# Routing and token statistics rebuilt, and dense projections placed between the small attention products

### What is the reference?

```python
def block(x):
    xn = layernorm(x)
    return x + gated_delta(xn) + experts(xn)

def experts(xn):                       # 8 experts, two of them for each token
    top_vals, top_idx = top_k(softmax(xn @ Wr), 2)          # weights normalised to sum 1
    return sum_e score_e * (relu(xn @ W1[e] + b1[e]) @ W2[e] + b2[e])

def gated_delta(xn):                   # 8 heads, DK = 128, DV = 64
    q, k, v = (silu(causal_conv4(xn @ W)) for W in (Wq, Wk, Wv))
    beta = sigmoid(xn @ Wb)
    g = -exp(A_log) * softplus(xn @ Wa + dt_bias)
    q, k = l2norm(q) * DK ** -0.5, l2norm(k)
    for t in tokens:                   # state S per sequence and head
        S = S * exp(g[t])
        S = S + outer(k[t], (v[t] - k[t] @ S) * beta[t])
        o[t] = q[t] @ S
    return (rmsnorm(o) * norm_w * silu(xn @ Wg)) @ Wo
```

### What was edited?

Routing: the 15 accumulating matmuls after the first that rank a batch become one more, and a scan on VectorE carries the counts; the first batch is taken out of the loop and its slots are placed before the second half of the next batch is normalised. GpSimd scatters straight from a wide table of token numbers; the 8 blank rows per expert go to SyncE as plain DMAs. Expert weights are loaded expert by expert during routing on SyncE's queue, attention weights behind routing's stores on ScalarE's queue. The decay statistics move into 26 expert tiles that are taken out of the loop: two steps a tile on VectorE, the exponentials on ScalarE, six matmuls on TensorE, and one store of them at the end of SyncE's indices. Attention: one half of two dense projections is put between the two halves of the small key products and query products.

```diff
@@ norm_and_route, sync
+            load_rows(0, 0)
             ... small weights ...
+            load_rows(0, 1)
+            load_expert(0)
+            with sp.Fori(1, NI) as i:
+                for par in range(2):
+                    load_rows(i, par)
+                load_expert(i)
+            sp.wait_ge(rest_known, 1)
+            for e in range(E):
+                row = sp.value_load(rest[0:1, e:e + 1], min_val=0, max_val=E * (N + P) - P)
+                sp.dma_start(ids_d[bass.ds(row, P), :], blank[:, :]).then_inc(rest_stored, 16)
@@ norm_and_route, gpsimd
-                    pool.tensor_copy(tok[:, par, :, 0], token[:, bass.ds(TI * i, TI)]).then_inc(idx_copied, 1)
-                    pool.tensor_copy(idx[:, par], where[:, bass.ds(TI * i, TI), :]).then_inc(idx_copied, 1)
-            for e in range(E):
-                pool.indirect_dma_start(ids_d[:, :], bass.IndirectOffsetOnAxis(ap=rest[:, e:e + 1], axis=0), blank[:, :], None).then_inc(rest_stored, 16)
+            for i in range(NI):
+                pool.wait_ge(located, i + 1)
+                for t in range(TI * i, TI * i + TI):
+                    for k in range(2):
+                        pool.indirect_dma_start(ids_d[:, :], bass.IndirectOffsetOnAxis(ap=where[:, t, k:k + 1], axis=0),
+                                                token[:, t:t + WIDE], None).then_inc(scattered[i % 2], 16)
@@ norm_and_route, tensor, rank(i)
-                nc.tensor.matmul(psR[:, 0, 0:TI * E], tri_lt[:, :], mk, start=True, stop=False)
-                for d in range(1, TI):
-                    nc.tensor.matmul(psR[:, 0, d * E:TI * E], ones[:, :], mk[:, 0:(TI - d) * E], start=False, stop=(d == TI - 1))
-                for t in range(TI):
-                    last = nc.tensor.matmul(psR[:, 1, 0:E], ones[:, :], mk[:, t * E:(t + 1) * E], start=(t == 0), stop=(t == TI - 1))
+                nc.tensor.matmul(psR[:, 1, 0:TI * E], ones[:, :], mk, start=True, stop=True)
+                nc.tensor.matmul(psR[:, 0, 0:TI * E], tri_lt[:, :], mk, start=True, stop=True).then_inc(ranked, 1)
@@ experts: sync
-            for tile, source in attention_sources:
-                sp.dma_start(tile, source).then_inc(attention_loaded, 16)
@@ experts: tensor (scalar and vector have a `between` of their own)
+            def between(t):
+                if t == TRIANGLES:
+                    pe.wait_ge(g_step, G_KNOWN)
+                    for tri, bank in ((tri_le, psG[0]), (tri_gt, psG[1])):
+                        nc.tensor.matmul(bank[:, 0:NT * H], tri[:, :], stat[:, :, 1, :], start=True, stop=True).then_inc(sums_ready, 1)
+                ... four sums over the lanes at two later tiles ...
@@ attention, tensor, after_keys
-            def after_keys(f, par, m):
+            def after_keys(f, par, m, nxt):
                 keys(f, par, 0)
+                project_head(f, 4, 0)
                 keys(f, par, 1)
-                project(f, 4)
+                project_head(f, 4, 1)
...
                 queries(f, par, 0)
+                if nxt is not None:
+                    project_head(nxt, 0, 0)
                 queries(f, par, 1)
@@ attention, tensor, scan
                     if c == 0:
+                        norms(m, 3)
                         read_queries(m, 0)
-                        norms(m, 3)
-                        if more:
-                            project_head(f, 0, 0)
                     solve(m, c)
```

More of the change, by code:

```diff
@@ L149, in norm_and_route @@
         top1 = sb("top1", [P, NT]); top2 = sb("top2", [P, NT])
-        taken = sb("taken", [P, E]); region = sb("region", [P, E]); region_i = sb("region_i", [P, E], I32)
-        token = sb("token", [P, NT], I32); tok = sb("tok", [P, 2, TI, WIDE], I32); idx = sb("idx", [P, 2, TI, 2], I32)
-        big = [sb(f"route{i}", [P, NT, E]) for i in range(7)]
+        counted = sb("counted", [P, E, TI + 1]); before = sb("before", [P, E, TI + 1]); carry = sb("carry", [P, E, TI + 1])
+        taken = counted[:, :, 0]
+        region = sb("region", [P, E]); region_i = sb("region_i", [P, E], I32)
+        token = sb("token", [P, NT + WIDE], I32)
+        big = [sb(f"route{i}", [P, NT, E]) for i in range(2)]
         r1 = [sb(f"row{i}", [P, NT]) for i in range(4)]
@@ L157, in norm_and_route @@
         jt = sb("jt", [1, MT]); jcmp = sb("jcmp", [1, MT, E]); jsum = sb("jsum", [1, MT])
-        part = sb("part", [P, 1]); beyond = sb("beyond", [P, E]); rest = sb("rest", [P, E], I32); blank = sb("blank", [P, WIDE], I32)
+        rest = sb("rest", [1, E], I32); blank = sb("blank", [P, WIDE], I32)
         jrow = sb("jrow", [1, MT, E]); room = sb("room", [P, E])
@@ L179, in _, with load_rows, load_expert @@
         def _(sp):
+            (w1, w1_v, w1_loaded), (w2, w2_v, w2_loaded), b1r, b2b = expert_params
+            def load_rows(i, par):
+                g = 2 * i + par
+                sp.wait_ge(xn_made, 4 * g + 4)
+                for l in range(LANES):
+                    sp.dma_start(x_in[CT * l:CT * l + CT, par], x_v[l, bass.ds(g, 1)].rearrange("o t a d -> (o t) a d")).then_inc(x_loaded[par], 16)
+            def load_expert(e):
+                sp.dma_start(w1[:, bass.ds(e, 1)], w1_v[:, bass.ds(e, 1)]).then_inc(w1_loaded, 16)
+                sp.dma_start(w2[:, bass.ds(e, 1)], w2_v[:, bass.ds(e, 1)]).then_inc(w2_loaded, 16)
+            load_rows(0, 0)
             sp.dma_start(w_small[:, :, 0:E], Wr.rearrange("(c p) e -> p c e", p=P)).then_inc(params, 16)
@@ L364, in _ @@
             scale(0, 1)
-            with dve.Fori(1, NI) as i:
+            logits(0, 0)
+            columns(0, 1)
+            normalise(1, 0)
+            logits(0, 1)
+            choose_two(0)
+            scale(1, 0)
+            place_two(0)
+            normalise(1, 1)
+            columns(1, 0)
+            scale(1, 1)
+            with dve.Fori(2, NI) as i:
                 normalise(i, 0)
@@ L391, in _ @@
             tot, tiles_f, end, base, zer8, tmp8 = e8
-            link(V.tensor_copy(part[:, :], token[:, 0:1]))
-            link(V.tensor_scalar(beyond[:, :], taken[:, :], part[:, 0:1], None, ALU.add))
-            V.tensor_copy(rest[:, :], beyond[:, :]).then_inc(rest_known, 1)
+            V.tensor_copy(rest[0:1, :], counted[0:1, :, 0]).then_inc(rest_known, 1)
             link(V.tensor_tensor(gap[:, :], top2[:, :], top1[:, :], op=ALU.subtract))
             gap_at = n[0]
-            link(V.tensor_tensor(tot[:, :], taken[:, :], region[:, :], op=ALU.subtract))
+            link(V.tensor_tensor(tot[:, :], taken, region[:, :], op=ALU.subtract))
             link(V.tensor_scalar(tot[:, :], tot[:, :], float(P - 1), None, ALU.add))
@@ L426, in _ @@
             link(V.tensor_tensor(wtop[:, :, 1], weight[:, :], second[:, :], op=ALU.mult))
[L428 to L452, removed]
+            counts["gap"] = gap_at
         @block.scalar
@@ L548, in _, with experts @@
             rank(NI - 1)
-            pe.wait_ge(step, counts["g"])
-            for dst, tri in ((psR[:, 0], tri_le), (psR[:, 1], tri_gt)):
-                nc.tensor.matmul(dst[:, 0:NT * H], tri[:, :], stat[:, :, 1, :], start=True, stop=True).then_inc(mm_step, 1)
-            for l, dst in enumerate((psL[:, 0], psL[:, 1], psT[:, 0, 0], psT[:, 0, 1])):
-                r = slice(CT * l, CT * l + CT)
-                nc.tensor.matmul(dst[:, 0:NT * H], ones[r, :], stat[r, :, 1, :], start=True, stop=True, tile_position=(CT * l, 0)).then_inc(mm_step, 1)
-def experts(nc, keep, dims, expert_params, xn_d, ids_d, yg_d, attention_sources, attention_loaded):
+def experts(nc, keep, dims, expert_params, xn_d, ids_d, yg_d, stats, stat_d):
     B, T, N, NT, NG, MT = dims
@@ L562, in experts @@
     last_row = E * (N + P) - P
+    tri_gt, ones = keep["tri_gt"], keep["ones"]
+    lg, stat, expa, dtb, tri_le = (stats[n] for n in ("lg", "stat", "expa", "dtb", "tri_le"))
+    PEEL = 14
+    AB_STEP, G_KNOWN, G_STEPS = 3, 27, 30
+    TRIANGLES, LANES_01, LANES_23 = 20, 22, 24
     with ExitStack() as ctx:
@@ L577, in experts @@
         w1s = sb("w1s", [P, 2, DC, HID]); hT = sb("hT", [P, 2, HC, P]); y = sb("y", [P, 2, D])
-        psX, psHT, psY = pair("psX"), pair("psHT"), pair("psY")
+        psX, psHT, psY, psG = pair("psX"), pair("psHT"), pair("psY"), pair("psG")
+        a_in, u, s1, s2, acc, ab, pos = (sb("stats_" + n, [P, NT, H]) for n in ("a_in", "u", "s1", "s2", "acc", "ab", "pos"))
+        g_step, exps_done, sums_ready, sums_read, stat_stored = (sem(n) for n in ("g_step", "exps_done", "sums_ready", "sums_read", "stat_stored"))
         ids_loaded = [sem(f"ids_loaded{i}") for i in range(2)]
@@ L597, in after, with steps @@
             return (q + 1, 0) if par else (q, 1)
-        def steps(eng, step):
+        def steps(eng, step, between=None):
             step(None, (0, 0), None)
@@ L604, in steps @@
             step((1, 0), (1, 1), (0, 1))
-            with eng.Fori(1, MT // 2 - 1) as i:
+            for i in range(1, PEEL):
+                for tile in ((i, 1), (i + 1, 0)):
```

(99 more changed lines are left out.)

122 lines of the change are left out of this document (55 added, 67 removed).

### What does the profiler show before the change?

The page is one execution under the profiler, slowest core; times in us unless marked ns, Lnnn a source line. Parts: engine busy times, 40 slices in busy tenths (PEclk is TensorE's granted clock), DMA queues, the critical chain, the costliest instruction groups (busy, mean ns, idle before and its releaser), DMA issues.

```text
span 2576.1 us, 93822 instructions
## 1 busy us (share of the span) xinstructions
PE 2182.4 (85%) x36541; PEld 1541.4 (60%) x36542; DVE 1901.0 (74%) x3913; ACT 1302.8 (51%) x3667; POOL 1139.2 (44%) x1146
## 2 busy tenths in 40 slices
PE   4651999999996888898988989888898888888886
PEld 4540999999982556465554645555455564545545
DVE  5664233223226989999899999988899898899995
ACT  0001344444334666656566566665656665565663
POOL 3774444444443244362543526334262443625333
PEclk9997999999998999999999999998999999999998
DMA  5565222222220000101001010010101001010000
GB/s 172 196 233 172 68 72 71 72 73 73 69 67 28 21 22 26 45 15 33 23 25 34 14 45 23 25 34 15 45 18 31 23 26 37 11 45 23 25 23 23
DMA packets 105643, 135.04 MB, mean 52 GB/s; under 512 B 39360, under 2 KB 78816, under 8 KB 105056
## 3 DMA queue, kind: packets, MB, share of 16 engines
q0 software_dynamic: 23552, 61.38, 7.7%
q1 hardware_dynamic: 62448, 40.55, 5.9%
q10 hardware_dynamic: 19312, 28.33, 3.1%
HBM read 76.18 MB, written 54.00 MB: 51 GB/s over the span
## 4 chain that ended last, share of the span: by engine, by line
PE 30%; DVE 20%; issue 9%; ACT 7%; DMA 2%; SPq 2%; DVEq 0%; ACTq 0%; PEldq 0%
PE att_psA L999 10%; DVE att_cv L1461 8%; PE att_psC L999 5%; DVE att_S L1575 3%; DVE att_lane_t L1545 3%; DVE att_lanes L1547 2%; PE att_psC L1082 2%; PE att_psS L1159 2%; PE att_psC L1105 2%; PE att_psA L1042 2%; PE att_psS L1013 1%; DVE att_O L1583 1%; ACT att_t L1342 1%; SPq L940 1%; PE att_psS L1124 1%
## 5 line engine op out<-in xcount | busy, mean ns | idle before, releaser
L1461 DVE SCALAR_TENSOR_TENSOR att_cv<-att_psA,att_cw,att_cv 128x508 f32<-128x508 f32 (+2 forms) x660 | 479.0, 737 | 7.6
L1795 POOL TENSOR_TENSOR att_Sd<-att_S,att_mst 128x1024 f32<-128x1024 f32 x128 | 242.9, 1903 | 459.3 <-DVE att_S L1575 436.2
L999 PE MATMUL att_psA<-att_xt,att_wqkv 128*128 128x512 f32 x880 | 431.3, 623 | 16.7 <-DMA att_xt<-xn_cols 12.4
L734 PE MATMUL moe_psHT<-moe_xT,moe_w1s 128*128 128x128 f32 x2176 | 268.1, 277 | 0.0
L999 PEld LDWEIGHTS att_psA<-att_xt,att_wqkv 128*128 128x128 f32 x880 | 157.3, 194 | 184.9 <-issue 156.9
L701 DVE TENSOR_TENSOR moe_y<-moe_psY,moe_b2b 128x256 f32<-128x256 f32 x136 | 57.7, 425 | 272.9 <-PE moe_psY L744 272.9
L744 PE MATMUL moe_psY<-moe_w,moe_hT 128*128 x1088 | 258.1, 380 | 0.0
L675 ACT ACTIVATE moe_hT<-moe_psHT,moe_b1T 128x128 f32<-128x128 f32 x544 | 155.5, 369 | 201.7 <-PE moe_psHT L734 201.7
L734 PEld LDWEIGHTS moe_psHT<-moe_xT,moe_w1s 128*128 128x128 f32 x2176 | 256.7, 194 | 0.2
L1461 DVE SCALAR_TENSOR_TENSOR att_cv<-att_psC,att_cw,att_cv 128x508 f32<-128x508 f32 (+2 forms) x300 | 214.3, 735 | 0.6
L744 PEld LDWEIGHTS moe_psY<-moe_w,moe_hT 128*128 128x128 f32 x1088 | 197.2, 191 | 21.4
(11 more groups left out here) (247 smaller groups left out, 4385.4 us busy)
## 6 DMA issues: line engine op xcount, KB each, us to landing
expert_out<-moe_y POOLq DMA_DIRECT2D x136, 128.0 KB, 2.0
route_x_in<-in_L_attn_x_dram SPq DMA_DIRECT2D x64, 128.0 KB
xn_rows<-route_xn ACTq DMA_DIRECT2D x16, 512.0 KB, 3.7
xn_cols<-route_xnT ACTq DMA_DIRECT2D x16, 512.0 KB, 3.8
moe_w<-in_L_ffn_W_dram ACTq DMA_DIRECT2D x2, 4096.0 KB, 24.2
att_xt<-xn_cols SPq DMA_DIRECT2D x16, 512.0 KB, 4.3
att_xr<-in_L_attn_x_dram SPq DMA_DIRECT2D x64, 128.0 KB, 2.7
out_dram<-att_xr SPq DMA_DIRECT2D x256, 32.0 KB
```

What stands on the lines that cost most here:

```text
L734: last = nc.tensor.matmul(psHT[par][:, c * P:(c + 1) * P], w1s[:, par, d, c * P:(c + 1) * P], xT[:, par, d], start=(d == 0), stop=(d == DC ...
L999: last = MM(pair_bank(m, j)[:, h, :], wqkv[:, c, (2 * j + h) * P:(2 * j + h + 1) * P], xt[:, c, :], start=(c == 0), stop=(c == DC - 1))
L1461: last = V.scalar_tensor_tensor(out=late, in0=by_lane(pair_bank(m, j)[:, h, :])[:, :, 0:LT - d], scalar=cw[:, 2 * j + h, TAPS - 1 - d:TAPS ...
L1795: G.tensor_tensor(new, old, bc(mst[:, par, c, 4:4 + LANES, hs], 3, DV), op=ALU.mult).then_inc(s["sd_done" if two else "sd_half"], 1)
```

### How long did it take before?

| what | before |
|---|---|
| median of 3 runs | 2582.22 us (2581.97 to 2591.17) |
| profiled execution, its own time | 2577.89 us |
| its span | 2576.1 us |
| mean granted TensorE clock | 0.973 |
| busy share: TensorE / VectorE / ScalarE / GpSimd | 85% / 74% / 51% / 44% |
| chain that ended last: PE / DVE / issue / ACT | 30% / 20% / 9% / 7% |
| GpSimd instructions at 20 to 40 us, at 40 to 60 us | 0, 16 |

### Did it help?

The kernel now needs 1.9% less time.

The kernel takes 2531.72 us after the change (median of 9 runs, 2524.38 to 2537.13), against 2580.93 us before (10 runs, 2570.87 to 2591.17). The ratio is 0.9811 with a 95% interval of 0.9793 to 0.9829: 49 us less.

The account below looks back on a forecast made before the run. It took GpSimd as last before the experts, TensorE as filling the expert stage, and VectorE as over 90% busy in attention. 2582 - 32 - 5 + 6 - 11 = 2540 us, 8 in 10 within 2515 to 2565.

Parts of the forecast that it names:

- two terms in the experts: Expert stage: a smoother start gains near 5 us; six products moved there cost near 6 us on TensorE.
- Routing, 32 us forecast: Before the experts: GpSimd, last to finish, starts near 32 us and ends near 195; experts begin near 205, 32 us gained.
- 5 us a batch: Routing: VectorE no longer waits 5 us a batch for the ranking; first batch of slots known about 10 us sooner.
- The statistics, forecast to leave the way: End of routing: token statistics end just before GpSimd does and leave the way along with it; no separate size.
- The forecast cost was 6: Expert stage: TensorE fills it, so the six products moved there cost near 6 us back.
- A smoother start of the experts, 5 us forecast: Start of experts: SyncE no longer queues ten attention loads ahead of their indices; near 5 us gained.
- Attention, 11 us forecast: Attention: dense work fills TensorE's 2.42 us issue gap between small query products; 0.7 us a group, 11 us in all.
- the danger: Attention: elimination starts 2 us later in 16 groups; with 20 us more in experts, near 2600 us; slower 0.04.

### Why was the prediction right, and where it was not?

The forecast was 2540 us and the time is 2531.72; it said 42 us less, and 49 were measured. The main cause is that the experts begin 33.8 us sooner, mostly because VectorE hardly waits any more for the ranking matmuls of each batch (37.8 us before, 1.3 after) and GpSimd has no blanks to write. Some of the closeness is luck: two terms in the experts were each too small and opposite in sign, and attention's came from another place than the one named. Its terms:

**Routing, 32 us forecast, 33.8 measured, by a partly wrong path.** The experts begin at 203.7 instead of 237.5 us. GpSimd issues 128 scatters of 1.26 us, and the changed kernel lets it begin 12.8 us sooner (42.9 to 30.1; 10 were forecast), spend 5.0 us less from the first to the last of them (173.8 to 168.8; 12 forecast), issue no blanks behind them (10.1 us, as forecast), and be followed by 4.8 us instead of 10.8 (not forecast at all). The forecast said that GpSimd was last and that the statistics ended just before it. In fact their 2 MB store went out 0.14 us behind GpSimd's last blank, landed 7.4 us later, at 234.3, and the last blank landed beside it, at 234.1, after 7.3 us where the seven others took 2.3. With the blanks back in the changed kernel, where no such store stands, the last blank took 2.2 us; so the 5 us of the shorter end are the store's, as far as the traces of one execution each can tell. With the blanks moved and nothing else, GpSimd ended ten microseconds sooner and the experts began only 1.3 us sooner, held by the store. Two chains of nearly equal length stood before the experts, and the change shortened both: VectorE's, which the statistics closed, and GpSimd's. Only then do the blanks count in full: putting them back in the changed kernel delayed the experts by 9.8 us.

What shortened VectorE's chain is above all the ranking. With the 16 ranking matmuls back in the changed kernel VectorE knew the last batch 33.7 us later, which is nearly all of the 34.3 us that the change had won there; the experts began at 216.9 us and the kernel took 2547.2 us, 15 more. TensorE's matmuls stand in VectorE's chain of each batch (38.0 us of wait in all), and at 21.4 us a batch VectorE starves GpSimd, which needs 20.2. The forecast had this as "5 us a batch" and used it for the first batch alone; the rest of GpSimd's waits it put down to its copies and its waits between batches. Ranking (13.2 us of the experts' start) and blanks (9.8) leave 10.8 of the 33.8 us; that they come from the first batch being placed ahead of the next one's second half and from the dropped copies was not tried apart.

**The statistics, forecast to leave the way.** With them back at the end of routing and all else changed, the kernel took 2525.97 us: the experts still began at 201.9, since VectorE's routing ends at 164.7 us now and not at 199.7, and the expert stage was 9.3 us shorter. So in this kernel their move gains nothing at the start and costs those 9.3 in the expert stage; for the whole kernel the loss is 6 us by the medians and 3 by the ratios, within the noise. The forecast cost was 6, for the six products on TensorE, and left out what else stands in the 26 tiles (two steps a tile on VectorE); how the 9.3 us divide was not tried. The move would have been needed only if VectorE had stayed as slow as before.

**A smoother start of the experts, 5 us forecast, 10 to 13 measured.** The third tile is turned (transposed on TensorE) 11.2 us behind the first index load instead of 21.1, and the fourth 15.0 instead of 27.7. The index loads no longer queue behind ten loads of attention weights, whose issues held SyncE to 250.6 us. The DMA engines are also freer (busy 0.13 of the first 10 us instead of 0.72), and the first tile is turned after 5.3 us instead of 9.1. And TensorE, which stood less, runs the 16 first-layer products of the third tile in 1.95 us instead of 3.62; the granted clock around them was 1.00 after (213 to 223 us) and 0.63 before (257 to 267 us). How the gain divides between these three was only read from the traces and not tried apart. The two terms add up: 12.7 us won by the fourth tile and 9.3 lost to the statistics are the 3.4 us by which the expert stage got shorter.

**Attention, 11 us forecast, 9 in the two traces at like clock, 18 to 22 in timed runs.** The size was near for the traces and low for the timed runs, and the place was wrong. The forecast took the gain from a gap of 2.42 us at issue between the small query products, and named as the danger that the second half of the key products would come 2 us later in each group. With the key products alone put back in one piece the kernel took 2551.8 us, as much as with both put back (2549.6): the gain hangs on the projection between the key products, and the one between the query products brings nothing by itself. (Whether the first would gain as much without the second was not run.) TensorE's part of one group, first before, then after:

```profile
1030.82 2.39 PE L1042 MATMUL att_psA<-att_kT 128*32 128x32 f32 x256 [1.15 <-ACT att_kT L1294]
...
1035.46 2.84 PE L999 MATMUL att_psC<-att_xt,att_wqkv 128*128 128x512 f32 x6 [1.19 <-issue]
1038.13 1.89 PE L1159 MATMUL att_psS<-att_wo,att_oT 128*128 128x256 f32 x8
```

```profile
994.42 1.30 PE L1128 MATMUL att_psA<-att_kT 128*32 128x32 f32 x128 [1.14 <-ACT att_kT L1381]
995.68 1.96 PE L1085 MATMUL att_psC<-att_xt,att_wqkv 128*128 128x512 f32 x4
997.57 1.46 PE L1128 MATMUL att_psA<-att_kT 128*32 128x32 f32 x128
...
1000.78 1.89 PE L1245 MATMUL att_psS<-att_wo,att_oT 128*128 128x256 f32 x8
```

From the first key product to the output product (L1159, now L1245) it was 7.31 us and is 6.36: the gap at issue, here 1.19 us, is filled. VectorE's waits in the steady part of attention (870 to 2520 us before, 835 to 2477 after; us in all, times, longest) say who needed that, first before, then after:

```profile
DVE att_Y L1513 <- PE att_psA L1042: 19.2, 13, 1.8
DVE att_xr L1618 <- PE att_psS L1159: 13.0, 14, 0.9
DVE att_cv L1456 <- ACT att_cv L1270: 11.3, 8, 1.8
DVE att_cv L1456 <- ACT att_cv L1282: 10.4, 5, 3.1
DVE att_S L1575 <- PE att_psS L1124: 5.6, 10, 1.3
```

```profile
DVE att_Y L1600 <- PE att_psA L1128: 20.3, 15, 1.7
DVE att_S L1662 <- PE att_psS L1210: 19.9, 17, 2.5
...
DVE att_cv L1543 <- ACT att_cv L1369: 1.4, 2, 1.1
DVE att_xr L1705 <- PE att_psS L1245: 0.3, 1, 0.3
```

VectorE adds the output product to the residual rows inside its elimination, and its order is fixed: it waited 0.93 us for it in each of 14 groups, 13.0 us, and waits 0.3 us in all now; with the key products in one piece it waited 12.9 again. Its waits for ScalarE's first tap, 21.7 us, fall to 1.4. Its wait for the key products themselves did not grow (19.2 and 20.3 us), which was the feared cost: the second half of them had stood behind a gap anyway, and stands behind a projection of about the same length instead. Only in the first group, where that projection waits for the key taps, is the elimination 3.3 us later (103.4 to 106.7; again 103.4 with the key products in one piece). Of what was won, VectorE gives part back at the state update, where its wait for TensorE grows from 5.6 to 19.9 us, and at the residual rows (4.8 to 11.8 us for their DMA). The books close: all of VectorE's waits in this part sum to 118.3 us before and 107.9 after, 10.4 less, and the part is 9.4 us shorter. With the key products in one piece they sum to 125.8 us, in a part of 1655.8 us.

**How much of TensorE's recovered time counted.** Its waits in attention, before and after:

```profile
PE att_psS L1052 <- issue: 37.1, 17, 2.8
PE att_psA L1042 <- issue: 29.8, 14, 2.5
...
PE att_psC L1105 <- DVE att_Y L1549: 5.5, 5, 2.0
```

```profile
PE att_psC L1191 <- DVE att_Y L1636: 29.4, 14, 4.0
...
PE att_psS L1138 <- issue: 8.1, 9, 2.8
...
PE att_psA L1128 <- issue: 1.6, 7, 0.4
```

Idle time at issue fell from 95.8 to 40.5 us, 55 us, and 9 us of it reached the end in the traces and some 20 in the timed runs: 29.4 us are now spent before the solve, waiting for VectorE. With the key products alone in one piece 66.4 us stand at issue and none of the time is won, so the 26 us saved there, at the key products, carry the gain. That VectorE paces this stage was forecast and is right.

### What carries over to other kernels?

Before a stage boundary, list every chain that ends there with the landing of its last DMA, not with its issue: here a store that took 7.4 us to land stood beside an engine that seemed last and stretched its last write by 5 us, and shortening that engine alone gave 1.3 us of 10. When a change shortens two such chains, try each part alone: one of them (the statistics' move) turned out to lengthen the next stage by 9 us without bringing it forward. In a stage whose engines wait for each other in a fixed order, ask of a filled gap which later wait it feeds; TensorE's 55 us were worth only what VectorE's own waits for it had been.

### What did the runs show of the hardware that was not expected?

TensorE stands for about 2.1 us at issue in nearly every group's run of 256 small key matmuls (14 gaps in 16 groups, 29.8 us before), and with four dense matmuls of 1.96 us in all between the halves hardly at all (7 gaps, 1.6 us). That the dense work lets the instruction stream catch up was argued from this and not shown. The Trainium skill, page Runtime: NRT & Kernel Launch, section "Instruction fetch mechanics", says that engines fetch their instructions in blocks ahead of execution and that this is mostly hidden. No run here shows what a gap at issue is made of; if it is such a fetch, then it was not hidden in these runs of small matmuls, where 95.8 us stood at issue in attention before. In the query part, where the same was done, the idle time left the products (37.1 to 8.1 us) and stayed as it was in the reads behind them (15.7 and 16.0 us), which have no dense work between them.

A 2 MB store stretched the landing of a small write issued just ahead of it: 7.3 us for the last blank, 2.3 us for the seven before it.

The runs of one kernel spread with TensorE's granted clock. With attention's old order in the changed kernel they took 2536.4 us at 0.977, 2543.4 at 0.975, and 2552.5 and 2554.4 at 0.973; the kernel before took 2562.2 us at 0.978 and 2584.0 at 0.967. With the new order the spread was 2524.4 us at 0.981 to 2537.1 at 0.974 in the changed kernel and 2533.2 at 0.980 to 2547.1 at 0.976 with the blanks back on GpSimd, but only 2523.3 to 2529.8 us at 0.970 to 0.972 with the statistics back in routing. That the old order suffers more from a low clock fits these numbers and is not shown by them.
